# A two-layer graph network: the order of sums, transposes and deviations in the node stages

### What does this kernel compute?

```python
# layer 0, nodes
out_s = scal @ Wl2_s * a * inv96
out_v = jnp.einsum('num,uv->nvm', vec, Wl2_v) * a[..., None] * inv96
conv = jnp.concatenate([out_s, out_v.reshape(n, 3 * MUL1)], axis=1)
x = _layernorm(x + sc + alpha * conv)
# layer 1, table and nodes
f_s, f_v = _lin(s_in, v_in, W1_s, W1_v, node_attr)      # gathered by edge_src
angle = 0.1 * (ms @ W3) * node_attr * (1.0 / np.sqrt(MUL0 + MUL1))
x = _layernorm(x + jnp.cos(angle) * sc + jnp.sin(angle) * conv)
```

### What does the change do?

Between the layers TensorE issues the sums two groups ahead, between the transposes and the table products of a group, with a product for nothing (`junk_products`) less. VectorE's node work is split into sums (with statistics) and factors, and the factors take one small operation less. After layer 1 the factors of two groups are worked out at once, one or two groups behind the sums, ScalarE's orders follow that, ScalarE asks for its square root table early, two of the four tiles of the last group are normed by VectorE, and the last group is stored in two parts. The angle computation takes one small operation less.

```diff
+BATCHES = (tuple((j,) for j in range(NG)), ((0,), (1, 2), (3, 4), (5,), (6,)))
...
             for j, g in enumerate(ORDER):
+                t = tiles_of(g)
+                if j == NG - 1:
+                    sp.wait_ge(s_x1v, 1)
+                    sp.dma_start(out_v[:, t[0]:t[2], :], XY[:, t[0]:t[2], :]).then_inc(s_out, 16)
+                    sp.wait_ge(s_x1, NG + j + 1)
+                    sp.dma_start(out_v[:, t[2]:t[-1] + 1, :], XY[:, t[2]:t[-1] + 1, :]).then_inc(s_out, 16)
+                    n_out += 2
+                    continue
...
 # ScalarE, between_layers: the order stays
                 for j in range(NG):
-                    deviation(0, j)
+                    deviation(0, (j,))
                     if j > 0:
                         table_1(j - 1)
-                    normed(0, j)
+                    normed(0, j, tiles_of(ORDER[j]))
                     columns_of(j)
...
 # ScalarE, after_layers
+                act.activation(sig[0:CH, 0, 0:1], zero_col[:, :], ACT.Sqrt)
                 for j in range(3):
                     self_scaled(j)
-                for j in range(NG):
-                    deviation(1, j)
-                    if j + 3 < NG:
-                        self_scaled(j + 3)
-                    normed(1, j)
+                deviation(1, (0,))
+                self_scaled(3)
+                normed(1, 0, tiles_of(ORDER[0]))
+                self_scaled(4)
+                deviation(1, (1, 2))
+                self_scaled(5)
+                normed(1, 1, tiles_of(ORDER[1]))
+                normed(1, 2, tiles_of(ORDER[2]))
+                self_scaled(6)
+                deviation(1, (3, 4))
+                normed(1, 3, tiles_of(ORDER[3]))
+                normed(1, 4, tiles_of(ORDER[4]))
+                deviation(1, (5,))
+                deviation(1, (6,))
+                normed(1, 5, tiles_of(ORDER[5]))
+                normed(1, 6, tiles_of(ORDER[6])[2:])
...
 # VectorE, factors of one or two groups
+                vec.wait_ge(s_sqrt, done + 1)
                 vec.reciprocal(inv_a[:, c], dev[:, c]).then_inc(s_newton, 1)
-                vec.tensor_tensor(inv_b[:, c], inv_a[:, c], inv_a[:, c], ALU.mult).then_inc(s_newton, 1)
+                vec.scalar_tensor_tensor(out=inv_b[:, c], in0=inv_a[:, c], scalar=-0.5, in1=inv_a[:, c], op0=ALU.mult,
+                                         op1=ALU.mult).then_inc(s_newton, 1)
                 vec.tensor_tensor(inv_c[:, c], inv_b[:, c], var[:, c], ALU.mult).then_inc(s_newton, 1)
-                vec.tensor_scalar(inv_b[:, c], inv_c[:, c], -0.5, 1.5, ALU.mult, ALU.add).then_inc(s_newton, 1)
-                vec.tensor_tensor(inv_dev[:, c], inv_a[:, c], inv_b[:, c], ALU.mult).then_inc(s_newton, 1)
+                vec.scalar_tensor_tensor(out=inv_dev[:, c], in0=inv_c[:, c], scalar=1.5, in1=inv_a[:, c], op0=ALU.add,
+                                         op1=ALU.mult).then_inc(s_newton, 1)
...
+            def last_normed():
+                vec.wait_ge(s_inv, batches_before(1, NG))
+                for i in tiles_of(ORDER[NG - 1])[:2]:
+                    ins = vec.tensor_scalar(XY[:, i, :], XY[:, i, :], inv_dev[:, i:i + 1], offset[:, i:i + 1],
+                                            ALU.mult, ALU.add)
+                ins.then_inc(s_x1v, 1)
+
+            def between_layers():
+                for j in range(NG):
+                    node_sums(0, j)
+                    node_factors(0, (j,))
+                self_rows()
+
+            def after_layers():
+                angles()
+                node_sums(1, 0)
+                node_sums(1, 1)
+                node_factors(1, (0,))
+                node_sums(1, 2)
+                node_sums(1, 3)
+                node_factors(1, (1, 2))
+                node_sums(1, 4)
+                node_sums(1, 5)
+                node_factors(1, (3, 4))
+                node_sums(1, 6)
+                node_factors(1, (5,))
+                node_factors(1, (6,))
+                last_normed()
...
 # TensorE, between_layers
                 conv_products(0, 0)
+                conv_products(0, 1)
                 for j in range(NG):
-                    if j + 1 < NG:
-                        conv_products(0, j + 1)
                     if j == NG - 1:
                         pe.wait_ge(s_v, NG - 1)
-                        junk_products(3, 3)
+                        junk_products(2, 3)
                     transposes(j)
-                    if j == NG - 1:
+                    if j + 2 < NG:
+                        conv_products(0, j + 2)
+                    elif j == NG - 1:
                         junk_products(1, 3)
                     pe.wait_ge(s_xT, j + 1)
                     if j > 0:
                         pe.wait_ge(s_fev, j)
                     products(1, ORDER[j], 3, C_FA, C_FB).then_inc(s_f1, 1)
```

More of the change, by code:

```diff
@@ L64, with batches_before, columns @@
 LAST = N - (NT - 1) * NP
+BATCHES = (tuple((j,) for j in range(NG)), ((0,), (1, 2), (3, 4), (5,), (6,)))
 BASE_AT = 3
+def batches_before(l, j):
+    return sum(b[-1] < NG * l + j for b in (*BATCHES[0], *(tuple(NG + i for i in b) for b in BATCHES[1])))
+def columns(l, batch):
+    t = [i for j in batch for i in tiles_of(ORDER[j])]
+    return slice(t[0], t[-1] + 1)
 def tiles_of(g):
@@ L227, in gnn @@
         s_x1 = sem("s_x1")
+        s_x1v = sem("s_x1v")
         s_f1 = sem("s_f1")
@@ L314, in _ @@
             for j, g in enumerate(ORDER):
+                t = tiles_of(g)
[6 more added lines that the diff above has]
+                    continue
                 sp.wait_ge(s_x1, NG + j + 1)
-                t = tiles_of(g)
                 if t[-1] < NT - 1:
@@ L416, in moved, with deviation, normed @@
                 return act.activation(out_t[:, i, :], product_ps(pair, k), ACT.Copy, scale=a_sb[:, i:i + 1])
[L418 to L421, removed]
+            def deviation(l, batch):
+                c = columns(l, batch)
+                act.wait_ge(s_var, NG * l + batch[-1] + 1)
                 act.activation(dev[:, c], var[:, c], ACT.Sqrt).then_inc(s_sqrt, 1)
-            def normed(l, j):
-                act.wait_ge(s_inv, NG * l + j + 1)
-                for i in tiles_of(ORDER[j]):
+            def normed(l, j, tiles):
+                act.wait_ge(s_inv, batches_before(l, j) + 1)
+                for i in tiles:
                     ins = act.activation(XY[:, i, :], XY[:, i, :], ACT.Identity, scale=inv_dev[:, i:i + 1],
@@ L708, in edge_steps, with node_sums @@
                         add_further(l, s - 1, 1 - k, base[q])
-            def node_group(l, j):
+            def node_sums(l, j):
                 t = tiles_of(ORDER[j])
@@ L713, in node_group @@
                 c = slice(t[0], t[-1] + 1)
-                n_a, n_b, n_c = (NG * l + j) * 4, NG * j, (NG * l + j) * 5
                 vec.wait_ge(s_conv, NG * l + j + 1)
@@ L753, in node_group, with node_factors @@
                 vec.tensor_scalar(var[:, c], square, 1e-5, None, ALU.add).then_inc(s_var, 1)
-                vec.wait_ge(s_var, NG * l + j + 1)
-                vec.wait_ge(s_sqrt, NG * l + j + 1)
+            def node_factors(l, batch):
+                c, done = columns(l, batch), batches_before(l, batch[0])
+                mean = moments[:, c, 0:1].rearrange("p i o -> p (i o)")
+                vec.wait_ge(s_sqrt, done + 1)
                 vec.reciprocal(inv_a[:, c], dev[:, c]).then_inc(s_newton, 1)
-                vec.wait_ge(s_newton, n_c + 1)
@@ L758, in node_group @@
-                vec.tensor_tensor(inv_b[:, c], inv_a[:, c], inv_a[:, c], ALU.mult).then_inc(s_newton, 1)
-                vec.wait_ge(s_newton, n_c + 2)
+                vec.wait_ge(s_newton, 4 * done + 1)
+                vec.scalar_tensor_tensor(out=inv_b[:, c], in0=inv_a[:, c], scalar=-0.5, in1=inv_a[:, c], op0=ALU.mult,
+                                         op1=ALU.mult).then_inc(s_newton, 1)
+                vec.wait_ge(s_newton, 4 * done + 2)
                 vec.tensor_tensor(inv_c[:, c], inv_b[:, c], var[:, c], ALU.mult).then_inc(s_newton, 1)
-                vec.wait_ge(s_newton, n_c + 3)
@@ L762, in node_group @@
-                vec.tensor_scalar(inv_b[:, c], inv_c[:, c], -0.5, 1.5, ALU.mult, ALU.add).then_inc(s_newton, 1)
-                vec.wait_ge(s_newton, n_c + 4)
-                vec.tensor_tensor(inv_dev[:, c], inv_a[:, c], inv_b[:, c], ALU.mult).then_inc(s_newton, 1)
-                vec.wait_ge(s_newton, n_c + 5)
+                vec.wait_ge(s_newton, 4 * done + 3)
+                vec.scalar_tensor_tensor(out=inv_dev[:, c], in0=inv_c[:, c], scalar=1.5, in1=inv_a[:, c], op0=ALU.add,
+                                         op1=ALU.mult).then_inc(s_newton, 1)
@@ L766, in node_group @@
+                vec.wait_ge(s_newton, 4 * done + 4)
                 vec.scalar_tensor_tensor(out=offset[:, c], in0=mean, scalar=-1.0, in1=inv_dev[:, c],
                                          op0=ALU.mult, op1=ALU.mult).then_inc(s_inv, 1)
```

(17 more changed lines are left out.)

### What did one profiled run look like?

How to read it: one execution, slowest core, us unless ns; L and a number is a source line. 1 busy time by engine, 2 the same in 40 slices (tenths; PEclk the granted TensorE clock), 3 DMA queues, 4 the chain that set the end, 5 groups by cost and what they waited for, 6 DMA issues and landing times.

```text
span 2128.3 us, 57009 instructions
## 1 busy us (share of the span) xinstructions
PE 1898.7 (89%) x17407; PEld 1605.8 (75%) x17408; DVE 1674.8 (79%) x4502; ACT 1487.9 (70%) x5259; POOL 1511.6 (71%) x1593
## 2 busy tenths in 40 slices
PE   7999889889889898898889989889898899898886
PEld 5787777777777777777777777777777777777776
DVE  5788888888888888887658888878888888888875
ACT  3777777777777777776457777777777777777764
POOL 4777777777777777777247777777777777777761
PEclk7999999999999999999999999999999999999999
DMA  6222222222222222222122222222222222222221
GB/s 181 70 76 73 76 73 74 75 74 74 75 74 73 76 73 74 74 74 73 28 63 76 74 75 74 74 74 74 73 75 74 74 73 76 73 74 75 74 65 39
DMA packets 162663, 158.02 MB, mean 74 GB/s; under 512 B 85603, under 2 KB 136216, under 8 KB 162618
## 3 DMA queue, kind: packets, MB, share of 16 engines
q0 software_dynamic: 75264, 128.55, 22.6%
q1 hardware_dynamic: 83818, 26.35, 5.1%
q10 hardware_dynamic: 3536, 2.52, 0.4%
HBM read 151.19 MB, written 6.10 MB: 74 GB/s over the span
## 4 chain that ended last, share of the span: by engine, by line
DVE 24%; issue 21%; DMA 17%; POOL 16%; PE 16%; ACT 3%; DVEq 2%; POOLq 1%; SPq 0%; ACTq 0%
DMA e_src<-ftab,idx 17%; POOL e_src L359 16%; PE PS L873 8%; DVE msg L692 4%; DVE hot L594 3%; DVE t L665 3%; PE PS L865 2%; DVE p L689 2%; DVE msg L699 2%; DVE hT L649 2%; PE PS L856 2%; DVE msg L691 1%; DVE msg L696 1%; DVE acc L591 1%; ACT e_sh L404 1%
## 5 line engine op out<-in xcount | busy, mean ns | idle before, releaser
L359 POOL DMA_INDIRECT e_src<-ftab,idx x1568 | 1483.8, 946 | 518.0 <-issue 474.1
L873 PEld LDWEIGHTS PS<-hot,msg 128*97 128x97 f32 x12544 | 1135.3, 169 | 300.4 <-issue 172.8
L873 PE MATMUL PS<-hot,msg 128*97 128x97 f32 x12544 | 1195.1, 254 | 157.7 <-ACT msg L411 81.8
L411 ACT ACTIVATE msg<-p,sh 128x64 f32<-128x64 f32 x3136 | 790.7, 335 | 408.0 <-DVE p L689 407.4
L404 ACT ACTIVATE e_sh<-e_src,sh 128x160 f32<-128x160 f32 x1568 | 539.7, 417 | 7.2 <-DMA e_src<-ftab,idx 1.9
L657 DVE TENSOR_TENSOR em<-e_src,PS 128x384 f32<-128x384 f32 x392 | 216.9, 553 | 282.2 <-DMA e_src<-ftab,idx 281.7
L865 PE MATMUL PS<-w_sb,hT 64*128 64x192 f32 x3136 | 368.0, 352 | 35.3 <-issue 18.4
L865 PEld LDWEIGHTS PS<-w_sb,hT 64*128 64x128 f32 x3136 | 251.9, 188 | 80.4 <-DVE hT L649 29.6
L856 PE MATMUL PS<-es,w_sb 32*128 32x256 f32 x784 | 276.1, 432 | 1.2 <-DVE XY L576 0.7
L388 ACT ACTIVATE sig<-PS 128x256 f32<-128x256 f32 x392 | 145.2, 371 | 143.3 <-PE PS L856 142.8
L665 DVE TENSOR_REDUCE t<-em 128x128 f32<-128x384 f32 x392 | 229.6, 586 | 0.0
(11 more groups left out here) (107 smaller groups left out, 424.0 us busy)
## 6 DMA issues: line engine op xcount, KB each, us to landing
e_src<-ftab,idx POOLq DMA_INDIRECT x1568
es<-es_t SPq DMA_DIRECT2D x196, 64.0 KB
idx<-src_t SPq DMA_DIRECT2D x196, 4.0 KB
sh<-sh_t SPq DMA_DIRECT2D x196, 16.0 KB
XY<-x_nodes SPq DMA_DIRECT2D x1, 2000.0 KB, 14.4
ftab<-FT ACTq DMA_DIRECT2D x6, 320.0 KB, 9.3
ftab<-FT SPq DMA_DIRECT2D x6, 320.0 KB, 2.5
nodes_out<-XY SPq DMA_DIRECT2D x6, 320.0 KB
```

Of the source, the lines that this page charges most:

```text
L359: pool.indirect_dma_start(out=e_src[:, q, u, :], out_offset=None, in_=ftab, in_offset=bass.IndirectOffsetOnAxis(ap=idx[:, half, k:k + 1], ...
L411: ins = act.activation(msg[:, k, u, 1 + m, 0:S0], p1[:, k, u, :], ACT.Copy, scale=sh[:, half, k * U + u, 1 + m:2 + m])
L873: ins = pe.matmul(s_ps(k)[:, c, 0:width], msg[:, k, u, c, :], onehot[:, u, :], start=(u == 0), stop=(u == U - 1))
```

### How long did it take before?

| what | value |
|---|---|
| median of 3 runs | 2132.15 us (2130.36 to 2134.3) |
| the profiled execution's own time, its span | 2130.12 us, 2128.3 us |
| mean granted TensorE clock | 0.974 |
| busy share PE, DVE, ACT, POOL | 89%, 79%, 70%, 71% |
| node stage between the layers: first sums | 1027.84 us |
| its last move of table rows begins, takes | 1080.90 us, 1.25 us |
| first gather of layer 1 | 1087.49 us |
| node stage after layer 1: first product | 2082.47 us |
| last norming on ScalarE begins, takes | 2123.66 us, 1.75 us |

### What was predicted before the run?

Each of two short stages was taken as bounded by a loop over seven node groups through several engines, the edge loops untouched. 2132.15 us plus 9.1 between the layers minus 5 after layer 1 gave 2136.3, call it 2136 us, range 2131 to 2141.

### Faster or slower?

Change in run time: +0.74%.

| | before | changed |
|---|---|---|
| median, 6 runs each | 2133.23 us | 2149.50 us (2146.81 to 2150.89) |
| ratio to before, 95% interval | 1 | 1.0074 (1.0062 to 1.0085) |
| the profiled execution's own time, its span | 2130.12, 2128.3 us | 2146.81, 2144.9 us |
| mean granted TensorE clock | 0.974 | 0.964 |
| first sums to last table move (stage between the layers) | 1027.84 to 1080.90: 53.06 us | 1028.76 to 1103.37: 74.61 us |

The kernel became 0.74% slower. The stage between the layers lost 21.55 us, the last stage gained 4.25 us; in the profiled executions the first edge loop took 0.92 us longer and the second 1.62 us shorter.

A forecast was written before the change was run, and what follows sets the result against it.

The forecast's parts named there:

- Where the change acts and what sets the turn: Two short stages, each a loop over seven node groups; between the layers ScalarE's unchanged order brings 3.67 us of sums on.
- The price of the order, 9.1 us: Between the layers: 3.67 us added, 0.96 and some 0.5 removed, about 2.2 more in each of four full turns.
- The first turn, forecast to cost 0.5 us: Between the layers: the first turn, not of the full form, costs about 0.5 us.
- TensorE's work priced at its durations of before: Between the layers: table products taken at 1.66 us and sums at 3.67 us, as read in the earlier profile.
- side case of 2145 us: TensorE's idle share rises to a third and its granted clock could drop, for some 2145 us; no separate chance given.
- The turn after them, forecast to become 0.3 us shorter: Between the layers: the sixth turn returns 0.3 us.
- The last stage, 5 us less: After layer 1: start about 2.2 us earlier, turns 3.3 less, last norming 0.3 less, output crowding perhaps 0.7 back.
- 3.3 forecast: After layer 1, VectorE: six turns of 4.35 us become six of 2.85, five factor chains of 0.95, about 1 waiting.
- The total: Whole kernel: 2132.15 + 9.1 - 5 = 2136.3, call it 2136 us; slower 0.46, within 0.2% 0.47, faster 0.07.

### Why was the prediction wrong: the loop was found, the clock left out of its sum?

The main cause of the measured outcome: TensorE now issues the sums of the group two ahead in front of the table products, while ScalarE still moves the table of one group before it norms the next. So the norming that the next transposes need starts only after the sums and the products, and TensorE waits for it, 2.13 us in the first of four turns and 2.98 us in the others. The longer turn is the smaller part of the loss; the larger part, some 14 us, is the lower clock that TensorE was granted in these turns and the one after them. With the sums alone put back, the changed kernel took 2124.26 us beside 2130.82 us for the kernel before (ratio 0.9970, 0.9957 to 0.9982), where the changed kernel's ratio is 1.0074 (2149.50 us beside 2133.23). That order alone, put into the kernel before, gave 1.0116 (1.0100 to 1.0133).

- **Where the change acts and what sets the turn** (ScalarE's unchanged order puts the sums onto the loop). Right. Swapping two lines of ScalarE, so that it norms first, brought the turn to 6.37 us, all of it TensorE's busy time, in three successive turns, and the kernel to 2121.4 us beside 2130.82.
- **The price of the order, 9.1 us: about 2.2 us in each of four turns.** Nearly right. With TensorE's wait filled by products that nobody reads, the clock stayed at 1.00 in the four turns and they took 9.42 us against 7.45 us before: 1.97 us each, 7.9 us in all. The first turn, forecast to cost 0.5 us, cost 0.2: from the first sums to the second group's transposes 12.12 us instead of 11.92. The two kernels that differ in the order but mostly run at full clock, the filled one and the one with the sums put back, have ratios of 1.0007 and 0.9970, a difference of 0.37% or 7.9 us, give or take some 3 us by their intervals.
- **TensorE's work priced at its durations of before.** This is the step that failed. The forecast's sum used the full-clock durations for the sums and the products, and kept the fall of the clock as a side case of 2145 us, outside its range of 2131 to 2141 us. That side case, about 9 us above the forecast, was too small as well. The measured turns were 10.97, 12.31, 12.64 and 13.43 us, that is 1.55, 2.89, 3.22 and 4.01 us above 9.42: 11.7 us. The turn after them, forecast to become 0.3 us shorter, took 9.25 instead of 7.35 us, with the granted clock at 0.52; the 2.2 us above the forecast are put down to the clock as an estimate, as no run held the clock at 1.00 in that turn under the new order. Together some 14 us came from the clock, more than from the order itself. The medians agree: filling the wait moved the ratio from 1.0074 to 1.0007, which is 0.67% or 14.3 us, again give or take some 3 us.
- **How the low clock looks within a turn.** TensorE idled for 2.13 us before the first slow turn and for 2.98 us before each of the others. In the second of the slow turns the clock was at 0.50 for the first 6.2 us after the wait, and at 0.99 for the rest; then the next wait came. The two stretches of that turn, with the columns us, busy times, granted clock, DMA share and GB/s:

```profile
1051.84:1058.00 6.16, 6.15 (x31) 5.38 (x32) 0.83 (x5) 0.95 (x3) 0.00 (x0) 0.50 0.07 21
1058.00:1064.10 6.10, 3.18 (x31) 2.95 (x30) 3.55 (x18) 2.87 (x8) 1.80 (x1) 0.99 0.11 34
```

  That is 1.2 GHz and then 2.4 GHz: thirty-one TensorE instructions, not of the same shapes, took 6.15 us in the first stretch and thirty-one 3.18 us in the second. Of the same shape, six products of the sums took 1.49 us at the low clock and 0.83 us at the full one. The Trainium skill, "TensorE: Matmul & The Clock Gate", in "Part 1: The HAM clock gate", says that the throttled state is the default and that activity releases it, with two levels only. The trace agrees on the two levels, with 0.50 and 0.99 in this turn, and TensorE was busy for 6.15 of the 6.16 us before the clock rose; that the throttled state is the default no run here shows.
- **The last stage, 5 us less.** Right within a microsecond: 45.83 to 41.58 us, 4.25 us less. Of that, 2.22 us are the earlier start of the first full group, now at 12.76 us after the stage's first product instead of 14.98: VectorE adds it before the single-tile group's factors, and waits 1.09 us for GpSimd's self terms but no longer for the root. From there to ScalarE's last norming the change saves 3.08 us more (23.13 instead of 26.21 us; 3.3 forecast), and from the start of that norming to the end it loses 1.05 us (5.69 instead of 4.64), as ScalarE norms six tiles there in 2.58 us instead of four in 1.75 and the last outputs follow. The square root table is loaded at 2111.14 us, in 1.28 us, and is there before the self terms are scaled at 2112.64 us; what this early load is worth by itself was not tried. The Trainium skill, "ScalarE: Activation LUTs", in "What ACT_TABLE_LOAD costs", states about 1283 ns for the load; this trace agrees, with 1.28 us. With only the order between the layers changed, the last stage kept its 45.79 us. How the 3.08 us split between shared factors and the shorter chain was not tried apart.
- **The total.** Order 7.8 (7.9 in the four turns, 0.2 before them, and by the forecast 0.3 back after them), clock some 14, last stage 4.25 less: about 17.5 us. The edge loops came out 0.7 us shorter together, so the spans of the profiled executions differ by 16.6 us; the medians differ by 16.3 us. The forecast had 9.1 less 5, which is 4.1 us. Without the clock the measured terms give about 3.6 us, which would lie inside its range; the clock term takes it out.

What stays open is when exactly the clock falls. In their profiled executions the kernel before had no low clock in this stage, with waits of 0.96 us in its turns, and the filled kernel none in its four turns, with waits of 0.23 us before the first and 1.06 us before the others. But the filled kernel had one in the turn after them, behind waits of 1.06 and 0.96 us (0.62 over the turn). The kernel with the sums put back had a turn with 0.68 behind waits of 1.36 and 0.96 us, and the one that norms first a turn with 0.64 behind 1.65 us. The filled kernel and the one with the sums put back also had a spell in the first sums, behind a wait of 1.79 us that the kernel before has there too, without one. So the new order's long waits brought the low clock in every one of their turns, in two kernels, but the length of the last wait alone does not sort the turns.

### What carries over to other kernels?

When work is moved ahead on one in-order engine, write down the loop through all engines and look at what the other queues do with their unchanged order: here moving the sums ahead on TensorE lost time until ScalarE's two lines were swapped (2149.5 us as changed, 2121.4 us with the swap, 2124.26 us with the sums left where they were, with intervals that overlap those of the swap). If the new loop leaves TensorE waiting in every turn, as here for 2.98 us, put a term for the lower clock into the sum as the likely case, not as a side case; here it was 1.55 to 4.01 us in a turn that takes 9.42 us at full clock. Products that nobody reads, put into such a wait, are a cheap way to tell the clock's share from the order's: here the turn went from between 10.97 and 13.43 us to 9.42 us.

### What did the runs show of the hardware?

That waits of 2.13 and 2.98 us were followed by a fall of the granted clock in every one of four turns, and that it came alike in two kernels on different runs (turns of 10.97, 12.31, 12.64 and 13.43 us in one; 10.97, 12.33, 12.64 and 13.44 us in the other), was not expected. Nor was it that the fall repeats from turn to turn. At 1.2 GHz the sums take longer and TensorE is busy for longer (10.46 us in the last of the four turns, 8.00 us in the first), the clock is back at 2.4 GHz by the table products at the turn's end (1.06 us for eight of them in each turn), but the wait of 2.98 us for ScalarE's table move and norming does not shrink with TensorE's slower work, and the clock falls again.
